# Window attention on one core: softmax sums taken in the pass for the maxima

**Profile.** The page is one execution under the profiler, slowest core; times in us unless marked ns, Lnnn a source line. Parts: engine busy times, 40 slices in busy tenths (PEclk is TensorE's granted clock), DMA queues, the critical chain, the costliest instruction groups (busy, mean ns, idle before and its releaser), DMA issues.

```text
span 6011.1 us, 296034 instructions
## 1 busy us (share of the span) xinstructions
PE 5012.2 (83%) x125589; PEld 3626.1 (60%) x125589; DVE 3668.6 (61%) x6377; ACT 2256.2 (38%) x4706; POOL 2200.8 (37%) x2548
## 2 busy tenths in 40 slices
PE   0068988889888988889888988888888898888987
PEld 0036666666666666666666666666666666666665
DVE  5736656566665666666565665656666666666665
ACT  0024433334343433344333433344334444343433
POOL 3123343333434344343433334333343434334343
PEclk9989999999999999999999999999999999999999
DMA  7844455444545445454554545454454544545444
GB/s 253 300 118 151 136 152 150 139 139 136 153 145 150 137 141 149 143 154 135 150 155 134 150 130 157 142 151 141 134 150 141 150 139 149 161 130 156 139 141 144
DMA packets 436620, 905.46 MB, mean 151 GB/s; under 512 B 67733, under 2 KB 277535, under 8 KB 435007
## 3 DMA queue, kind: packets, MB, share of 16 engines
q1 hardware_dynamic: 359391, 653.50, 36.0%
q0 software_dynamic: 75872, 232.37, 12.3%
HBM read 564.44 MB, written 321.20 MB: 147 GB/s over the span
## 4 chain that ended last, share of the span: by engine, by line
PE 57%; DVE 13%; issue 13%; DMA 9%; POOL 4%; ACT 2%; SPq 1%; DVEq 0%; POOLq 0%; ACTq 0%
PE pvb L685 14%; PE stb L662 8%; PE proj L589 7%; PE proj L607 7%; PE stb L667 6%; PE mxb L650 6%; DVE rr L973 6%; PE proj L577 6%; PE proj L559 3%; DVE vt L879 3%; DMA qs<-q_mem 3%; DVE nm L967 2%; DMA k_mem<-knat 2%; DMA b_mem<-qnat 2%; POOL xs L453 1%
## 5 line engine op out<-in xcount | busy, mean ns | idle before, releaser
L823 ACT ACTIVATE prob<-stb 128x512 f32<-128x512 f32 (+1 forms) x2496 | 1283.1, 562 | 1691.9 <-PE stb L667 1691.0
L967 DVE TENSOR_REDUCE nm<-mxb 128x2 f32<-128x448 f32 x2322 | 1350.4, 617 | 568.2 <-PE mxb L650 556.5
L511 POOL TENSOR_TENSOR ostage<-osc,ostage 128x256 f32<-128x256 f32 x576 | 416.5, 732 | 2652.7 <-DVE osc L977 2651.1
L685 PE MATMUL pvb<-prob,vt 128*32 128x64 f32 (+1 forms) x27648 | 1122.0, 247 | 79.3 <-issue 79.2
L685 PE MATMUL pvb<-prob,ones 128*32 128x64 f32 (+1 forms) x27648 | 1101.7, 243 | 76.1 <-issue 75.6
L973 DVE RECIPROCAL rr<-pvb 128x256 f32<-128x256 f32 x576 | 1007.6, 1749 | 140.4 <-PE pvb L685 137.4
L667 PEld LDWEIGHTS stb<-qs,ks 128*64 128x64 f16 x19968 | 846.6, 113 | 309.4 <-issue 102.6
L667 PE MATMUL stb<-qs,ks 128*64 128x128 f16 (+1 forms) x19968 | 965.5, 219 | 67.6 <-issue 67.4
L662 PE MATMUL stb<-bl,bhot 66*64 66x512 f16 (+1 forms) x4992 | 968.6, 387 | 33.3 <-issue 31.4
L685 PEld LDWEIGHTS pvb<-prob,vt 128*32 128x32 f32 x27648 | 712.5, 113 | 313.2 <-issue 311.0
L650 PE MATMUL mxb<-ks,qs 128*64 128x256 f16 x9288 | 770.2, 278 | 129.1 <-DVE nm L967 119.2
(11 more groups left out here) (68 smaller groups left out, 4170.3 us busy)
## 6 DMA issues: line engine op xcount, KB each, us to landing
ks<-k_mem SPq DMA_DIRECT2D x588, 208.0 KB, 3.5
qs<-q_mem SPq DMA_DIRECT2D x582, 192.0 KB, 5.1
k_mem<-knat SPq DMA_DIRECT2D x196, 416.0 KB, 3.3
ostage<-in_x POOLq DMA_DIRECT2D x392, 192.0 KB
q_mem<-qnat SPq DMA_DIRECT2D x196, 384.0 KB, 2.9
b_mem<-qnat SPq DMA_DIRECT2D x194, 384.0 KB, 3.2
out_x<-ostage POOLq DMA_DIRECT2D x384, 192.0 KB, 5.4
qs<-in_x SPq DMA_DIRECT2D x64, 768.0 KB, 7.1
```

Of the source, the lines that this page charges most:

```text
L685: mm = nc.tensor.matmul(o, v, prob[:, g, h].rearrange("p r q -> p (r q)")[:, c0:c0 + n], start=(blk == m and m % 2 == 0 and g == 0 and kin ...
L823: nc.scalar.activation(prob[:, g, :, r0:r0 + n, :], stb[g][:].rearrange("p (h r q) -> p h r q", h=GH, r=2)[:, :, r0:r0 + n, :], ACT.Exp).t ...
L967: nc.vector.tensor_reduce(nm[:, m // 6, 2 * g:2 * g + 2, m % 6], windows, axis=AX.XY, op=ALU.max, negate=True).then_inc(max_done, 1)
```

**Starting point.**

| | before |
|---|---|
| time, median of 3 | 5997.69 us |
| profiled execution: its own time / span | 6012.71 / 6011.1 us |
| mean granted TensorE clock | 0.966 |
| busy: TensorE / VectorE / ScalarE / GpSimd | 5012.2 / 3668.6 / 2256.2 / 2200.8 us |
| chain that ended last | PE 57%, DVE 13%, issue 13%, DMA 9%, POOL 4% |
| reciprocals `rr<-pvb` (VectorE) | 576, 1007.6 us busy |
| products with ones (TensorE) | 27648 of 125589 matmuls |
| exponentials `prob<-stb` (ScalarE) | 2496, 1283.1 us busy |
| ScalarE copy without a bias, 128x384 | 491 ns |
| `b_mem` transfers, issue to landing | median 3.7 us |

**Computes.**

```python
q = einsum('bchw,oc->bohw', gn(x), q_weight)          # blocks of 64 queries
kv = einsum('bchw,oc->bohw', gn(x), kv_weight)        # padded by 3, windows of 196 keys
attn = einsum('bnqd,bnkd->bnqk', q, k) * SCALE
attn = softmax(attn + rel_h + rel_w, axis=-1)
out = x + einsum('bnqk,bnkd->bnqd', attn, v)
```

**Change tried.** The logits of the maxima pass now hold the biases too (a second product, of `bl` with the 0/1 matrix `mhot`). ScalarE takes the exponential of the logits less their maximum in place, with the sum of each row, and then the logarithm of the sums; VectorE subtracts it from the negated maximum. The result is turned, split into two f16 parts, and stored as four rows of `bl` instead of two, so that the exponentials in `expo` are already divided by their sums. The products with ones, the reciprocals and `osc` are gone; windows are four blocks instead of two, and VectorE adds them from PSUM to the residual. The copies of the values are all VectorE's. The bias projections come one step earlier, before the query projections, and the first unit of the pass waits for the biases and keys of both groups.

```diff
-    steps[1] = [("K", 2, 0, 0)]
-    steps[2] = [("K", 2, 0, 1), ("B", 1, 0, 0)]
-    steps[3] = [("N", 0, 1), ("B", 1, 0, 1)]
-    steps[4] = [("V", 1, 0)] + ... + [("B", 1, 1, 0)]
-    steps[5] = ... + [("B", 1, 1, 1)]
-    steps[6] = [("Q", 2, 0, 0)]
-    steps[7] = [("Q", 2, 0, 1)] + ...
+    steps[1] = [("K", 2, 0, 0), ("B", 1, 0, 0)]
+    steps[2] = [("K", 2, 0, 1), ("B", 1, 0, 1)]
+    steps[3] = [("B", 1, 1, 0), ("N", 0, 1)]
+    steps[4] = [("V", 1, 0)] + ... + [("B", 1, 1, 1)]
+    steps[5] = [("Q", 2, 0, 0)] + ...
+    steps[6] = [("Q", 2, 0, 1)]
+    steps[7] = [("K", 2, 1, 0)] + ...
...
-    steps[10] = [("N", 1, 0), ("K", 2, 1, 0)]
+    steps[10] = [("N", 1, 0)]
...
             # SyncE, one row
-                    store_shift(1, p0 + at(t, ("N", 0, 1)))
                     store_b(0, p0 + at(t, ("B", 1, 0, 1)))
                     load_k((t + 2) % NB, 0, n0 + 16 * (2 * t + 5))
-                    load_shift(now, 1, h0 + 64 * t + 64)
                     load_b(nxt, 0, n0 + 16 * (2 * t + 3))
+                    store_shift(1, p0 + at(t, ("N", 0, 1)))
+                    load_shift(now, 1, h0 + 128 * t + 128)
+                    store_b(1, p0 + at(t, ("B", 1, 1, 1)))
+                    load_b(nxt, 1, n0 + 16 * (2 * t + 4))
...
             # TensorE
             def maxima(t, unit, number):
-                    pe.wait_ge(max_done, number - 1)
+                    pe.wait_ge(sum_done, number - 1)
-                for i in range(2):
-                    for half in range(2):
+                for low in range(2):
+                    for i in range(2):
+                        for half in range(2):
...
+                            if low == 0:
+                                rows = qs[:, t % 2, h, NQ * m:NQ * m + NQ]
+                                tiles = ks[:, h, even:odd + 1:odd - even, NQ * m:NQ * m + 2 * NQ]\
+                                    .rearrange("p s (n q) -> p s n q", n=2)
+                            else:
+                                rows = bl[0:68, t % 2, h % GH, NQ * m:NQ * m + NQ]
+                                tiles = mhot[:, g, m % 2:m % 2 + 2, :].rearrange("p n (s q) -> p s n q", s=2)
+                            mm = nc.tensor.matmul(o, rows, tiles, start=(low == 0 and i == 0), stop=(low == 1),
...
             def weigh(t, m, g, number, window):
-                    for kind in range(2):
-                        for h in range(GH):
...
-                            v = vt[...] if kind == 0 else ones[:]
+                    for h in range(GH):
+                        col = 256 * g + NQ * (blk % 4)
...
-                            if ahead and unit % 6 == 0 and unit < 12:
-                                pe.wait_ge(moved_b[unit // 6], b0 + (t + 2) * MB)
-                                pe.wait_ge(moved_k[unit // 6], k0 + (t + 2) * MK)
+                            if ahead and unit == 0:
+                                for g in range(GROUPS):
+                                    pe.wait_ge(moved_b[g], b0 + (t + 2) * MB)
+                                    pe.wait_ge(moved_k[g], k0 + (t + 2) * MK)
...
             # ScalarE; in a step after expo, with the task between the early and the late units
+            def sums(t, unit, number):
...
+                act.wait_ge(max_done, number + 1)
+                for i in range(2):
+                    at_m = (slice(None), m // 6, 2 * g + i, slice(m % 6, m % 6 + 1))
+                    ins = nc.scalar.activation(windows[:, i], windows[:, i], ACT.Exp, bias=nm[at_m], accum_out=sm[at_m])
+                ins.then_inc(sum_done, 1)
+            def logs(half, done):
+                act.wait_ge(sum_done, done)
+                nc.scalar.activation(ls[:, half], sm[:, half], ACT.Ln).then_inc(log_done, 1)
...
             # VectorE
+            def norms(half, done):
+                dve.wait_ge(log_done, done)
+                nc.vector.tensor_tensor(nt[:, half], nm[:, half], ls[:, half], ALU.subtract).then_inc(norm_done, 1)
...
-            def window(w, number, done, steps):
+            def window(t, w, stage, done):
+                dve.wait_ge(stage_in, stage)
                 dve.wait_ge(pv_done, done)
-                nc.vector.reciprocal(rr[:], bank[:, 256:512]).then_inc(dve_step, 1)
...
```

More of the change, by code:

```diff
@@ L30 @@
 NSTAT = 6
-WINDOWS = NB // 2
+WINDOWS = NB // 4
+LOW = 2048.0
 EDGE = -1
@@ L63, in plan @@
     steps[0] = [("V", 0, 3)] + ([("W", 0, 3)] if top else [])
-    steps[1] = [("K", 2, 0, 0)]
-    steps[2] = [("K", 2, 0, 1), ("B", 1, 0, 0)]
-    steps[3] = [("N", 0, 1), ("B", 1, 0, 1)]
-    steps[4] = [("V", 1, 0)] + ([("W", 1, 0)] if low else []) + [("B", 1, 1, 0)]
-    steps[5] = ([("Z", 0)] if edge else []) + [("B", 1, 1, 1)]
-    steps[6] = [("Q", 2, 0, 0)]
-    steps[7] = [("Q", 2, 0, 1)] + ([("Z", 1)] if edge else [])
+    steps[1] = [("K", 2, 0, 0), ("B", 1, 0, 0)]
+    steps[2] = [("K", 2, 0, 1), ("B", 1, 0, 1)]
+    steps[3] = [("B", 1, 1, 0), ("N", 0, 1)]
+    steps[4] = [("V", 1, 0)] + ([("W", 1, 0)] if low else []) + [("B", 1, 1, 1)]
+    steps[5] = [("Q", 2, 0, 0)] + ([("Z", 0)] if edge else [])
+    steps[6] = [("Q", 2, 0, 1)]
+    steps[7] = [("K", 2, 1, 0)] + ([("Z", 1)] if edge else [])
     steps[8] = [("V", 1, 1)] + ([("W", 1, 1)] if low else []) + [("Q", 2, 1, 0)]
     steps[9] = [("Q", 2, 1, 1)]
-    steps[10] = [("N", 1, 0), ("K", 2, 1, 0)]
+    steps[10] = [("N", 1, 0)]
     steps[11] = [("K", 2, 1, 1)]
@@ L152, in build @@
         nm = sb("nm", [P, 2, 4, 6], F32)
-        nmt = sb("nmt", [24, 2, P], F16)
-        rr = sb("rr", [P, 4 * NQ], F32)
-        osc = sb("osc", [P, 2, HALVES, BLOCK, 2 * BLOCK], F32)
+        sm = sb("sm", [P, 2, 4, 6], F32)
+        ls = sb("ls", [P, 2, 4, 6], F32)
+        nt = sb("nt", [P, 2, 4, 6], F32)
+        nmt = sb("nmt", [24, 2, 2, P], F16)
         ostage = sb("ostage", [P, 2, HALVES, BLOCK, SIDE], F32)
@@ L158, in build @@
         r_hl = sb("r_hl", [96, 4 * BLOCK, DH], F16)
-        bhot = sb("bhot", [66, GROUPS, 2, P], F16)
+        bhot = sb("bhot", [68, GROUPS, 2, P], F16)
+        mhot = sb("mhot", [68, GROUPS, 3, P], F16)
         masks = sb("masks", [P, 4], F32)
-        ones = sb("ones", [P, DH], F32)
         ident = sb("ident", [P, P], F32)
@@ L229, in build @@
         max_done = sem("max_done")
+        sum_done = sem("sum_done")
+        log_done = sem("log_done")
+        norm_done = sem("norm_done")
         win_done = sem("win_done")
         win_free = sem("win_free")
-        res_done = sem("res_done")
         stage_in = sem("stage_in")
@@ L239, in build @@
         STEPS = 2 * TILES
-        N_CONST = 16 * (3 + 5 + HEADS)
-        ZEROS = 6
+        N_CONST = 16 * (3 + 6 + HEADS)
+        ZEROS = 5
         HEAD = 2
@@ L254, in _ @@
             sp.dma_start(bhot[:].rearrange("p g s k -> p (g s k)"), bhot_c).then_inc(const_in, 16)
+            sp.dma_start(mhot[:].rearrange("p g s k -> p (g s k)"), mhot_c).then_inc(const_in, 16)
             sp.dma_start(ident[:], ident_c).then_inc(const_in, 16)
@@ L321, in store_shift @@
             def store_shift(half, number):
-                sp.wait_ge(proj_hi, number + 1)
+                sp.wait_ge(proj_lo, number + 1)
                 sp.sem_inc(passed_sp, 1)
-                for h in range(2):
-                    sp.dma_start(s_mem[half].rearrange("g (p h) (m q) -> h (g p) m q", h=2, q=NQ)[h],
-                                 nmt[:, half, NQ * h:NQ * h + NQ]).then_inc(stored_s, 16)
+                for low in range(2):
+                    for h in range(2):
+                        sp.dma_start(s_mem[half, low].rearrange("g (p h) (m q) -> h (g p) m q", h=2, q=NQ)[h],
+                                     nmt[:, half, low, NQ * h:NQ * h + NQ]).then_inc(stored_s, 16)
             def load_shift(par, half, n):
@@ L330, in load_shift @@
                 sp.sem_inc(passed_sp, 1)
-                sp.dma_start(bl[64:66, par, :, 6 * NQ * half:6 * NQ * half + 6 * NQ], s_mem[half])\
-                    .then_inc(moved_s, 16)
+                sp.dma_start(bl[64:68, par, :, 6 * NQ * half:6 * NQ * half + 6 * NQ],
+                             s_mem[half].rearrange("l g h c -> (l g) h c")).then_inc(moved_s, 16)
             store_z(0, PROAT["Z", 0])
@@ L354, in _ @@
             store_shift(0, PROAT["N", 0, 0])
-            load_shift(0, 0, 32)
+            load_shift(0, 0, 64)
             store_q(0, PROAT["Q", 1, 0, 1])
@@ L363, in _ @@
                 n0 = sp.snap(b * (32 * NB))
-                h0 = sp.snap(b * (64 * NB))
+                h0 = sp.snap(b * (128 * NB))
                 z0 = sp.snap(b * 32)
@@ L391, in _ @@
                     store_shift(0, p0 + at(t, ("N", 1, 0)))
-                    load_shift(nxt, 0, h0 + 64 * t + 96)
+                    load_shift(nxt, 0, h0 + 128 * t + 192)
                     store_k(1, p0 + at(t, ("K", 2, 1, 1)), k0 + (t + 2) * MK)
@@ L505, in _ @@
                     load_seg(b if far < NB else b1, far % NB)
[L507 to L512, removed]
```

(123 more changed lines are left out.)

19 lines of the change are left out of this document (6 added, 13 removed).

**Outcome.** Slower: a run takes 26.3% more time than it did.

The kernel takes 7588.38 us (median of 4 runs, 7578.98 to 7595.25) against 5998.75 us before, a ratio of 1.263 (95% interval 1.2595 to 1.2668). It is slower by about 1590 us, far outside the range.

What follows compares the result with a forecast made beforehand. TensorE, 83% busy, was taken to set the pace. Terms: -590 + 510 - 150 - 170 + 190 + 290 = +80 us, so 6080 us, range 5740 to 6400; slower by over 0.2% had chance 0.56.

Steps and rivals of the forecast that it cites:

- TensorE's own work about even: TensorE's products: those with ones go (590 us), bias products in the maxima pass come (510 us), so only 80 us less.
- Reciprocals and fewer instructions, 320 us of gain: Reciprocals leaving VectorE save TensorE waits, 150 us; about 18,000 fewer TensorE instructions shorten issue gaps by some 170 us.
- the forecast for that case (5600 us): Strongest way to the other side: ScalarE keeps up, biases arrive in time, both last terms vanish; kernel ends near 5600 us.
- ScalarE, 190 us: Maxima pass: ScalarE makes exponentials of every unit before its bank is free, a loss of 190 us in all.
- The price of a unit: ScalarE's time for one unit's exponentials in the maxima pass: 0.44 us for each 128x224, 0.9 us a unit.
- 4.4 us against 3.9: Where three units share a step, ScalarE needs 1.1 + 2.7 + 0.6 = 4.4 us against about 3.9 of TensorE.
- The transfers, 290 us: First unit of the maxima pass needs both groups' biases two steps after the last bias product: 290 us lost.
- 3 us a row: Bias path of 9.5 us, less about 4 us of TensorE work and some 2 of issue gaps, per block row.
- both losing terms: ScalarE's exponentials before a bank is free, 190 us, and the first unit's wait for both groups' biases, 290 us.

**Why the prediction was wrong.**

The main cause of the loss is that TensorE was held up by two things which the change put in its way, and ran at the lower clock behind many of these waits: ScalarE's new work in the loop of the maxima pass, and the transfers that the new order asks for earlier. With the order of steps and transfers put back, and a wait for each group's biases alone, the kernel took 6801.9 us instead of 7588.4: the transfers cost 786 us. With ScalarE's new work (exponentials, sums, logarithm) also taken out, it took 5770.4 us: that work cost 1031 us more. Nothing else is needed: that last kernel is 4.3% faster than the kernel before (ratio 0.957, 0.954 to 0.961).

Which of the two is larger is not shown, since each hides part of the other and they were taken away whole in one order only. ScalarE's work with the old order leaves the kernel 12.8% slower than before. The new order without the exponentials and sums, but with the logarithm, leaves it 15.6% slower (6900.3 us, one run). And with a copy in place of the logarithm alone, TensorE's waits for transfers rose from 847 to 1286 us and only some 180 us were won.

Point by point:

- **TensorE's own work about even** (590 us of products with ones against 510 us of bias products): right in the main. Without the two causes TensorE was busy 5038 us against 5012 before, at granted clocks of 0.964 and 0.966: 26 us more where 80 less were forecast, with some 38 us of it (an estimate, 0.20 us for each of two units in 96 rows) due to two units of a row whose bias products run on 32 rows there. Four bias products take 0.22 us, as forecast.
- **Reciprocals and fewer instructions, 320 us of gain:** right in size. Without the two causes TensorE's issue gaps came to 256 us against 455 before (forecast 170 less), and its waits for VectorE's maxima to 1 us against 119 (forecast 150 less). That kernel came out 260 us ahead of the kernel before, where the forecast for that case (5600 us) was 400 us ahead.
- **ScalarE, 190 us:** this step failed in size, by a factor of five (1031 us). The price of a unit was right: 0.9 us forecast, 0.86 us from one unit to the next in the trace. Two things were missing. The sum compared ScalarE's load with TensorE's in the steps of three units, 4.4 us against 3.9, as if each engine could run ahead of the other. But a unit goes from TensorE to VectorE to ScalarE and only then frees its bank, and the lists of the engines tie these together: the maximum of a step's third unit stands in VectorE's list behind the copy of a projection, and ScalarE's half of that copy behind the exponentials of the first two units. In the trace ScalarE idles 1.23 us for that maximum, and TensorE, whose second unit of the next step needs the bank, 0.84 us. No run changed this order, so its share alone is not shown. And the logarithm was not priced at all: with a change of table before and behind it, it holds ScalarE for 2.8 us, twice a row, ahead of the softmax exponentials of its step. Nor did the sum see what lies behind ScalarE: when its new work went, with the old order in place, TensorE's direct waits for it fell from 461 to 10 us, its waits for transfers from 361 to 105 and its busy time from 5418 to 5038. Of ScalarE's parts, taken out alone from the changed kernel, exponentials and sums were worth 688 us and the table changes 179 us (one run each); their shares with the transfers out of the way were not measured.
- **The transfers, 290 us:** this step too failed in size (786 us). The price "3 us a row" was right in kind, and it named the wait that came longest, the biases' (4.0 us a row: 379.5 us over 94 waits). It looked at one path of three. The bias products, a step earlier, also waited for the queries' load (284 us), and the shift rows, now four with four stores, came late for the scores (184 us) and in one row of the trace held the biases' store back by 2.7 us in the queue. In all 786 us, with the lower clock behind the waits.
- **The clock:** put at nothing, though the trace before showed it. Behind a gap of 2.09 us, products that take 0.40 us at full clock took 0.65, at a granted clock of 0.50 (the third figure from the end of the last line, which covers 3035 to 3038 us):

```profile
3033.12 0.30 PE L685 MATMUL pvb<-prob,ones 128*32 128x64 f32 x3 [2.09 <-issue]
...
3036.33 0.65 PE L685 MATMUL pvb<-prob,vt 128*32 128x128 f32 x8
...
3035.00:3038.00 3.00, 3.00 (x72) 2.25 (x64) 1.33 (x4) 0.85 (x3) 2.72 (x5) 0.50 0.69 225
```

In the changed kernel TensorE was busy 624 us longer with the same matmuls than in the kernel without the two causes, at a mean granted clock of 0.870 against 0.964. In one row of its trace, the five microseconds behind a wait of 4.34 us for the biases were granted 0.51, the level of 1.2 GHz.

So the direction was right, forecast with a chance of 0.56, and both losing terms were named. But each was priced as one wait at full clock, 480 us together where the two cost 1818, and the range was laid around their sum.

On the logarithm the Trainium skill, ScalarE: Activation LUTs, section "Table sets: the hidden batching unit", says that a logarithm followed by an exponential needs one table load, since one set holds both. This trace differs: the sets alternate, with 193 loads ahead of the logarithm and 200 ahead of the exponentials, and the measurement decides. The 1283 ns that the page gives for one load (section "What ACT_TABLE_LOAD costs") is the mean of the rows here.

**What to carry to other kernels.**

When an engine with time to spare is put into a loop between two others, price the round trip of one buffer, not the load of the engine: here ScalarE, busy for 60% of the span, still held TensorE up. Before moving a consumer earlier, follow each of its inputs back through its store, its load and the order of the issuing queue, and price a wait of TensorE with the slower stretch behind it. When two waits lie one behind the other, remove them both in one of the runs; alone, each can show too little.

**What the runs showed of the hardware.**

A sum taken along with an activation is a second instruction, `ACTIVATION_READ_ACCUMULATOR`, 213 ns in the mean; it overlaps its neighbours, so that a pair of exponential and read takes 0.43 us from start to start. Products on 32 rows between products on 128 rows cost TensorE about half as much again (0.64 us for a unit instead of 0.44 with 68 rows, both at a granted clock of 1.00), although their column counts are equal. And exponential and logarithm were given different tables, at 1.28 us for each change.
